# One-hot matrices of the first merge by eight small compares instead of one large one, and register loads of sixteen words

### What does this kernel compute?

```python
def conv(x, src, dst, edge_attr, W_msg, W_edge, W_root, b):
    msg = x[src] @ W_msg + edge_attr @ W_edge
    agg = jax.ops.segment_max(msg, dst, num_segments=x.shape[0])
    agg = jnp.where(jnp.isneginf(agg), 0.0, agg)
    return agg + x @ W_root + b

c1 = leaky_relu(conv(x, src, dst, edge_attr_32, W1_msg, W1_edge, W1_root, b1))
c2 = leaky_relu(conv(c1, src, dst, edge_attr_32, W2_msg, W2_edge, W2_root, b2))
out = layernorm(x + c2)
```

### Which lines change?

In the first merge the single `tensor_tensor` compare of a batch, 128x1024 elements with both operands broadcast, becomes eight `tensor_scalar` compares of 128x128, each against one column of `rel`. In both merges TensorE's queue loads sixteen words before every second batch, in place of eight before each.

```diff
-            def load_words(at):
+            def load_words(at, n):
                 return nc.values_load_multi_w_load_instructions(
-                    step_words[0:1, at:at + BATCH], engines=[mybir.EngineType.PE], min_val=0, max_val=(CH - 1) * D,
+                    step_words[0:1, at:at + n], engines=[mybir.EngineType.PE], min_val=0, max_val=(CH - 1) * D,
...
-                    words = load_words(k * BATCH)
+                    if k % 2 == 0:
+                        words = load_words(k * BATCH, min(2 * BATCH, TP - k * BATCH))
...
-                        chunk_at, place_at = words[i], within((words[i] * BACK + (k * BATCH + i) * SLOT) % (RING * C * SLOT), (RING * C - 1) * SLOT)
+                        word = words[k % 2 * BATCH + i]
+                        chunk_at, place_at = word, within((word * BACK + (k * BATCH + i) * SLOT) % (RING * C * SLOT), (RING * C - 1) * SLOT)
...
-                    n = min(BATCH, T - k * BATCH)
-                    nc.vector.tensor_tensor(
-                        onehot[:, k % NS, 0:n, :], count[:].rearrange("p (a n) -> p a n", a=1).broadcast_to([P, n, P]),
-                        rel[:, k * BATCH:k * BATCH + n].rearrange("p (t a) -> p t a", a=1).broadcast_to([P, n, P]),
-                        ALU.is_equal).then_inc(made, 1)
+                    for i in range(min(BATCH, T - k * BATCH)):
+                        t = k * BATCH + i
+                        last = nc.vector.tensor_scalar(onehot[:, k % NS, i, :], count[:], rel[:, t:t + 1], None, ALU.is_equal)
+                    last.then_inc(made, 1)
```

### What did one profiled run look like?

One profiled execution on the slowest core, in us unless ns is written; L12 is line 12 of the kernel. 1 busy time (PEld: TensorE's weight loads), 2 busy tenths in 40 slices (PEclk: granted clock), 3 DMA queues, 4 the chain that ended last, 5 costly groups with the idle time before them and its releaser, 6 DMA issues.

```text
span 1928.5 us, 38310 instructions
## 1 busy us (share of the span) xinstructions
PE 1611.8 (84%) x11618; PEld 1356.3 (70%) x11618; DVE 1283.6 (67%) x2433; ACT 1085.6 (56%) x2452; POOL 1340.7 (70%) x1748
## 2 busy tenths in 40 slices
PE   4999999999988888886999999999977766656663
PEld 2678888778787777774777777777866665655653
DVE  2765555555565554543777777777716888999997
ACT  2344444444323445453666666666626788888886
POOL 6767777777455555555777777777578888888763
PEclk9999999999999999997999999999988999999886
DMA  7668878887657888885777777777667999999995
GB/s 128 177 161 218 232 212 220 223 217 213 207 184 247 266 273 291 291 296 179 200 207 218 210 209 215 208 210 217 176 207 205 268 269 286 285 299 289 285 289 142
DMA packets 544347, 440.20 MB, mean 228 GB/s; under 512 B 445603, under 2 KB 446954, under 8 KB 544154
## 3 DMA queue, kind: packets, MB, share of 16 engines
q1 hardware_dynamic: 476380, 282.87, 51.6%
q0 software_dynamic: 38032, 77.00, 15.8%
q10 hardware_dynamic: 29742, 77.88, 10.8%
HBM read 264.25 MB, written 173.37 MB: 227 GB/s over the span
## 4 chain that ended last, share of the span: by engine, by line
PE 36%; POOL 31%; DVE 15%; issue 14%; DMA 2%; ACT 1%; SPq 1%; POOLq 0%; DVEq 0%; ACTq 0%
POOL arena L363 24%; PE ps L549 20%; POOL onehot L409 6%; PE ps L462 6%; DVE stats L931 4%; PE ps L453 3%; DVE arena L929 3%; DVE arena L926 3%; PE ps L433 3%; PE ps L422 2%; DVE arena L949 1%; DMA arena<-nodes,src_perm 1%; PE ps L427 1%; PE ps L441 1%; SPq L235 0%
## 5 line engine op out<-in xcount | busy, mean ns | idle before, releaser
L549 PE MATMUL ps<-hold,onehot 128*128 x4688 | 636.7, 294 | 232.6 <-POOL onehot L409 149.7
L549 PEld LDWEIGHTS ps<-hold,onehot 128*128 128x128 f32 x4688 | 586.4, 204 | 283.4 <-issue 283.0
L363 POOL DMA_INDIRECT arena<-in_x_dram,src_all x392 | 378.3, 965 | 127.5 <-issue 116.0
L462 PEld LDWEIGHTS ps<-w_root,onehot 97*128 97x128 f32 x3136 | 396.1, 192 | 95.8 <-issue 95.4
L363 POOL DMA_INDIRECT arena<-nodes,src_perm x392 | 370.0, 944 | 124.2 <-issue 122.6
L462 PE MATMUL ps<-w_root,onehot 97*128 97x128 f32 x3136 | 413.5, 275 | 0.0
L851 DVE TENSOR_TENSOR_SCAN arena<-keep,arena,ps 96x512 f32<-96x512 bf16 x196 | 248.4, 1268 | 168.4 <-PE ps L433 167.2
L409 POOL CAST onehot<-keep 128x256 f32<-128x256 uint8 x588 | 318.9, 587 | 57.0 <-PE ps L549 30.4
L669 ACT COPY arena<-ps 128x384 f32<-128x384 f32 x392 | 166.7, 477 | 277.1 <-PE ps L549 277.0
L911 DVE TENSOR_TENSOR onehot<-count,rel 128x1024 f32<-128x1024 bf16 x147 | 195.0, 1327 | 169.1 <-PE ps L549 148.4
L379 POOL CAST arena<-onehot 128x1024 uint8<-128x1024 f32 x147 | 153.0, 1041 | 164.4 <-DVE onehot L911 163.4
(11 more groups left out here) (101 smaller groups left out, 1538.7 us busy)
## 6 DMA issues: line engine op xcount, KB each, us to landing
root<-arena ACTq DMA_DIRECT2D x196, 384.0 KB
arena<-root SPq DMA_DIRECT2D x196, 384.0 KB, 4.7
nodes<-arena SPq DMA_DIRECT2D x98, 384.0 KB, 3.1
arena<-nodes SPq DMA_DIRECT2D x98, 384.0 KB
arena<-in_x_dram SPq DMA_DIRECT2D x97, 384.0 KB
arena<-in_x_dram SPq DMA_DIRECT2D x48, 768.0 KB, 7.8
out_dram<-arena SPq DMA_DIRECT2D x48, 768.0 KB, 4.6
keep<-onehot_bytes POOLq DMA_DIRECT2D x147, 128.0 KB, 4.7
```

What stands on the lines that cost most here:

```text
L363: nc.gpsimd.indirect_dma_start(out=gathered[t.ring][0:t.p, i, 0:D], out_offset=None, in_=table_in, in_offset=bass.IndirectOffsetOnAxis(ap= ...
L462: last = nc.tensor.matmul(no_ps[m % 2][:, i * P:(i + 1) * P], nodes_t[m % NODE_RING][0:D + 1, i * P:(i + 1) * P], w_root[0:D + 1, layer * ...
L549: nc.tensor.matmul(ps_bytes[:, bass.ds(place_at, SLOT)].bitcast(F32), onehot[:, k % NS, i, :], flat[:, bass.ds(chunk_at, P)], start=False, ...
```

### What were the times without the change?

| | |
|---|---|
| time, median of 3 runs (lowest, highest) | 1935.56 us (1934.22, 1937.63) |
| time of the profiled execution | 1930.28 us |
| span of the profile | 1928.5 us |
| PE, weight loads, VectorE, ScalarE, GpSimd busy | 84%, 70%, 67%, 56%, 70% |
| merge matmuls (L549), both merges | 4688 records, 636.7 us busy |
| one-hot compares (L911) | 147, 195.0 us busy |
| casts to bytes on GpSimd (L379) | 147, 153.0 us busy |
| first and last start of L911 | 525.9 and 888.0 us |

### What was expected?

The prediction took VectorE to replace TensorE as the bound of the first merge: +22 to +30 us there, some 3 us back in the second merge, about +23 us in sum. It forecast 1958 us, range 1902 to 1990 us.

### Did it help?

The edit cost 0.83% of the run time.

The kernel takes 1953.40 us after the change (median of 11 runs, 1946.95 to 1959.60), against 1937.63 us before in the same sessions (11 runs, 1924.37 to 1945.33). The ratio is 1.0083 with a 95% interval of 1.006 to 1.0106: slower by about 16 us (12 to 21 by the interval).

The account below looks back on a forecast made before the run.

Parts of the forecast that it names:

- the compares and the cast take turns: First merge: eight small compares, 1.6 to 1.8 us a batch, and GpSimd's cast were expected to run in turn, all in SBUF.
- the size of that term: First merge: compares 1.7, cast 0.9 and waiting 0.1 us make a period of 2.65 to 2.7 us, +22 to +30 us.
- VectorE set the pace in place of TensorE: First merge: with a period of 2.65 to 2.7 us against 2.47, VectorE was to become the bound.
- the words: First merge: half the loads could give back about 29 us if sixteen words cost what eight do, but hidden behind VectorE.
- TensorE's stall before a batch: First merge: 88.1 us of waits on weight loads in 141 pieces, 0.62 us each, read as one word load, 0.596 us.
- some 3 us back in the second merge: Second merge: TensorE mostly waits for GpSimd's casts; fewer word loads may give back some 3 us.
- The step that promised a gain: Second merge: fewer word loads may give back some 3 us.
- a loss of the compares' own: First merge: eight small compares taking turns with the cast were to cost +22 to +30 us over 147 batches.
- a small gain of the loads: Second merge: some 3 us back from fewer word loads; in the first merge the saved loads are hidden.
- The strongest way to the other side: First merge: compares don't exclude the cast, VectorE needs 1.7 of 2.2 us, kernel about 1903 us; chance of faster 0.30.

### Why the time rose, and where the prediction was right and wrong

**The cause.** The kernel got slower by 16 us, 1937.63 to 1953.40 us (ratio 1.0083, 1.006 to 1.0106), because two parts that cost nothing alone get in each other's way. In the profiled executions 13.4 us of it lie in the first merge. These are its lengths, from the first start of a compare to the last:

| first merge, us | eight words before each batch | sixteen words before every second |
|---|---|---|
| one large compare | 362.1 | 360.0 |
| eight small compares | 360.5 | 375.5 |
| eight small compares, GpSimd's cast cut to 8 columns | 357.0 | 359.5 |

The reading of words stalls TensorE's queue. With eight words before each batch that leaves TensorE a pause before most of them, and a batch comes every 2.48 us; VectorE's eight compares, which wait in part for GpSimd's cast, need 2.38 us and just fit. With sixteen before every second batch the pauses are gathered: the two batches of a pair could follow back to back in 3.83 us, then comes a pause of about 1 us or more. VectorE's compares can't keep up with the second batch of the pair, and can't work ahead in the pause, since only two slots of one-hot matrices exist and the next is freed when TensorE has done its first batch after the pause.

What this costs shows mostly as later word loads, and less as waits of the matmuls for VectorE. TensorE's queue comes to the next word load only after it has waited for the compares of the second batch, so late compares start the load late, and the next pair begins 0.22 us behind the load's end. Means over 71 pairs of batches in the first merge, from the times of the single records, in us:

| sixteen words before every second batch | first matmul of a pair to start of its next word load | word load, or the two together | rest, to the first matmul of the next pair | whole pair |
|---|---|---|---|---|
| large compare | 2.89 | 1.78 | 0.25 | 4.92 |
| small compares (the whole change) | 3.29 | 1.59 | 0.22 | 5.10 |
| the whole change, cast cut to 8 columns | 2.90 | 1.70 | 0.30 | 4.90 |
| the whole change, two loads of eight words | 3.10 | 1.90 | 0.24 | 5.23 |

With the whole change the queue goes on with the second batch within 0.12 us of the last compare in 58 of the 71 pairs (18 of 71 with the large compare), and in these the word load starts 1.50 to 1.68 us after that compare. On average it starts 0.40 us later than with the large compare; the load itself is 0.19 us shorter, and the pair 0.19 us longer, some 13 us in 71 pairs. In the kernel before two batches took 4.97 us.

The profile puts 38.9 us of TensorE's waits in this merge down to VectorE, against 0.8 us before. Only 6.6 us of them are such; in the others the word load ended last. Two runs test the account. With the cast cut to 8 columns eight compares take 1.66 us, fit into any batch, and the whole change then takes 1933.50 us (ratio to the kernel before 0.9971), with no loss left. With two loads of eight words at the place of the one of sixteen the time stays high, 1964.11 us (ratio 1.0117), though part of that is that the two loads together take longer. No run has a third slot, so that the ring's two slots are what keeps VectorE from working ahead rests on the start times (a compare begins 0.09 us after TensorE has freed the slot) and not on an experiment.

**Right: the compares and the cast take turns.** The prediction took a batch of compares to be 1.6 to 1.8 us by itself, and 0.9 us more for the cast. Measured were 1.66 us without the cast and 2.38 us with it: the mean compare goes from 281 to 373 ns, and the longest from 389 to 1536 ns. The Trainium skill, SBUF — State Buffer, section "Who interferes with whom", says that VectorE's two-port mode and GpSimd exclude each other for a whole instruction, and that `tensor_scalar` can enter that mode while `tensor_tensor` with both inputs in SBUF contends with GpSimd's reads. The trace agrees in that both forms are held up (the large compare took up to 2.317 us with the cast and at most 1.227 us without), and that GpSimd's cast keeps its 1.04 us; which port does it, no run here shows.

**Wrong: the size of that term, and with it what it costs.** The prediction set 1.7 + 0.9 + 0.1 us, a period of 2.65 to 2.7 us in place of 2.47, and from it +22 to +30 us for the compares (its own periods differ by 0.18 to 0.23 us, which makes +26 to +34 us in 147 batches). The cast added 0.72 us and not 0.9, and with the compares alone changed the period came to 2.47 us, just what TensorE had needed with its pauses. That kernel took 1932.54 us (ratio 0.9989, 0.9961 to 1.0017): no loss at all, though TensorE's waits changed from its own queue (57.7 to 5.4 us) to VectorE (0.8 to 51.3 us). Nor does VectorE set the pace in place of TensorE in the whole change, as was forecast: it stands idle for 42.8 of 355 us of the first merge, and before the first batch of a pair the word load is what ends last in 70 of 72 cases.

**Wrong: the words.** The prediction said that half as many loads could give back up to 29 us if sixteen words cost what eight do, and that this would be hidden under VectorE's longer batch. A load of sixteen takes at least 1101 ns and one of eight 587 ns, so there was next to nothing to give back: with the loads alone changed the kernel took 1936.30 us (ratio 1.0005, 0.9975 to 1.0036). Nor are the loads hidden. They are half of the cause, by where they stand. The prediction also took TensorE's stall before a batch, 0.62 us, for the length of one load, 0.596 us. That length is the median over both merges; in the first merge of the kernel before it is 852 ns, and part of each load is hidden:

```profile
L535 PEldq TENSOR_LOAD <-step_words x143: 587/852/1940, 531.1 to 884.8; - x143
```

The Trainium skill, DMA: Bandwidth & Descriptors, section "Latency and other measured facts", gives a `tensor_load` a floor of about 600 ns; the shortest load of eight words, 587 ns, is close to it, and the one of sixteen lies far above, so that here the number of words decides.

**Wrong: some 3 us back in the second merge.** From the last filling of a bank ahead of it to the end of the span it took 528.1 us before and 539.8 us after. It took 539.8 us with the loads alone changed too, and 537.0 us with the compares alone, which don't touch it, so most of this is spread between executions. From 1500 to 1800 us TensorE's mean granted clock was 0.93 to 0.95 before, 0.85 to 0.88 after, and 0.86 to 0.93 with the compares alone; whether the gathered loads cost a few us there stays open. The step that promised a gain isn't borne out.

**So the total was hit by luck, out of two errors.** The forecast was 1958 us, from a loss of the compares' own and a small gain of the loads. The time was 1953.40 us, from neither alone; that the two changes lose only together was not foreseen. The strongest way to the other side, compares that don't exclude the cast, did not come about; even with the cast nearly gone the whole change reached 1933.50 us, not 1903, because the word loads had become no cheaper.

### What carries over to other kernels?

Where two engines hand batches over through a ring of two slots, compare each engine's time with the shortest interval between the other's batches and not with the mean: a pause that stood before every batch is slack for the partner, and gathering the same pauses into half as many takes it away. Change one thing at a time when two engines are within a few per cent of each other, as here at 2.38 and 2.48 us: two changes that each measure as nothing can cost 0.8% together. Where a queue waits for a partner and has a slow instruction of its own behind that wait, lateness of the partner is paid at the slow instruction: check a wait that the profile puts down to the partner against the time at which the partner was done. Here 32.4 of 38.9 us did not belong to it. Before batching register loads, look at the duration of one: if it grows with the words, fewer and longer loads save nothing.

### What was not expected of the hardware?

A load of words from SBUF into the registers of TensorE's queue took at least 587 ns for eight words and 1101 ns for sixteen, so about (1101 - 587) / 8 = 64 ns for each further word. While the first merge ran most were longer still, with a median of 852 ns for eight words in the kernel before and of 1704 ns for sixteen in the run with the loads alone, and 4248 ns for the first load of the merge in the kernel after. What makes them longer is open.
